# Router logits of a fused adaptive FFN: tokens as the stationary operand, without the copy and the transposing fold

### What does this kernel compute?

```python
x  = x + _L0_ffn_ref(_L0_cond_ref(x, itok_B_0_30, L0_cond_weights), ...)   # cond: out[b] = W[subject[b]].T @ x[b]
# inside _L0_ffn_ref, x is the conditioned input:
base_out = x @ base_W.T + base_b                      # 512 -> 512
logits   = x @ router_W.T + router_b                  # 512 -> 15 (padded to 16 here)
probs    = softmax(logits)
topk_p, topk_i = top_k(probs, 8)                      # weights per expert through expert_map
h        = einsum('btd,erd->bter', x, A)              # 8 experts of rank 16 = 128 rows
lora     = einsum('bter,eor->bto', h * w[..., None], B) * SCALING
return base_out + lora
# second layer: gate/up/down FFN (1376 hidden) with one low-rank adapter per sample, then a dense 512x512
# layer whose outputs are masked by softmax cluster hits; both layers are added to x
```

### Which lines change?

The conditioned tokens become the stationary operand, a block of 128 features by 128 tokens at a time, and the router weights move through: 32 columns (high and rest) against `xc_hi` and 16 columns (high) against `xc_lo`. The result lands with tokens on partitions, 32 sums per block, so ACT's copy, `fold_rt` and the step `turn` go. DVE adds bias and the two groups of sums in two operations where it had one. In the lists DVE's `route` and ACT's exponential now stand at the step `router`, ahead of `up` 7, where they stood behind it.

```diff
 FRONT_STEPS = [("cond", h) for h in range(CONDS)] \
-    + [("router", 0), ("turn", 0), ("probs", 0), ("expand", 0), ("h", 0)] \
+    + [("router", 0), ("probs", 0), ("expand", 0), ("h", 0)] \
...
-        7: ([("cond", 7)], [("router", 0)], [("turn", 0)]),
+        7: ([("cond", 7)], [("router", 0)], []),
...
-        ("first_base", 0), ("router", 0), ("early_h", 0), ("turn", 0), ("early_base", 0), ("early_base", 1),
+        ("first_base", 0), ("router", 0), ("early_h", 0), ("early_base", 0), ("early_base", 1),
...
                     elif step == "router":
-                        act.wait_ge(pe["router"], t.count(1, 1))
-                        copy(logit_t, spare[0:2 * NR, :]).then_inc(spare_free, 1)
-                    elif step == "turn":
                         act.wait_ge(exp_ready, t.count(1, 1))
                         nc.scalar.activation(logit, logit, ACT.Exp).then_inc(exp_done, 1)
...
-                dve.wait_ge(pe["turn"], t.count(1, 1))
-                nc.vector.tensor_tensor(logit, spare[:, 0:BLK * NR].rearrange("p (b n) -> p b n", b=BLK),
-                                        rbias[:].unsqueeze(1).to_broadcast([P, BLK, NR]), ALU.add)\
-                    .then_inc(spare_free, 1)
-                dve.wait_ge(spare_free, t.count(SPARE, USE["turn", 0] + 1))
-                link(nc.vector.tensor_reduce(stat[:, 0, :], logit, AX.X, ALU.max), 1)
+                sums = spare[:, 0:BLK * 2 * NR].rearrange("p (b m n) -> p b m n", b=BLK, m=2)
+                dve.wait_ge(pe["router"], t.count(1, 1))
+                link(nc.vector.tensor_tensor(logit, sums[:, :, 0, :],
+                                             rbias[:].unsqueeze(1).to_broadcast([P, BLK, NR]), ALU.add), 1)
+                nc.vector.tensor_tensor(logit, sums[:, :, 1, :], logit, ALU.add).then_inc(spare_free, 1)
+                dve.wait_ge(spare_free, t.count(SPARE, USE["router", 0] + 1))
+                link(nc.vector.tensor_reduce(stat[:, 0, :], logit, AX.X, ALU.max), 2)
...
                     ten.wait_ge(lo["xc"], t.count(CONDS, CONDS))
-                    for k in range(KD):
-                        mm = product_packed(spare[0:2 * NR, :], rt[:, k, :], chunk3(xc_p, k, 0, N), k == 0, k == KD - 1)
-                elif step == "turn":
-
-                    passed(ten)
                     for b in range(BLK):
-                        mm = nc.tensor.matmul(spare[:, b * NR:(b + 1) * NR], logit_t[:, b * P:(b + 1) * P], fold_rt[:],
-                                              start=True, stop=True)
+                        both = slice(b * 2 * NR, (b + 1) * 2 * NR)
+                        high = slice(b * 2 * NR, b * 2 * NR + NR)
+                        for k in range(KD):
+                            nc.tensor.matmul(spare[:, both], xc_hi[:, k, b * P:(b + 1) * P], rt[:, k, :],
+                                             start=k == 0, stop=False, skip_group_check=True)
+                            mm = nc.tensor.matmul(spare[:, high], xc_lo[:, k, b * P:(b + 1) * P], rt_hi[:, k, :],
+                                                  start=False, stop=k == KD - 1, skip_group_check=True)
```

More of the change, by code:

```diff
@@ L237, in adaln_ffn_kernel @@
         ranks = sb("ranks", [P, 2, N])
-        logit_t = ranks[0:2 * NR, 1, :]
         xc = ranks[:, 0, :].rearrange("p (h k n) -> p h k n", h=2, k=KH)
@@ L259, in adaln_ffn_kernel @@
         ident = sb("ident", [P, P])
-        fold_rt = sb("fold_rt", [2 * NR, NR])
         fold_ct = sb("fold_ct", [2 * CL, CL])
@@ L313, in adaln_ffn_kernel @@
         out_y = [sem(f"out_y{a}") for a in range(2 * KD)]
-        pe = {q: sem("pe_" + q) for q in ("gate", "up", "down", "cond", "router", "turn", "probs", "expand", "h",
+        pe = {q: sem("pe_" + q) for q in ("gate", "up", "down", "cond", "router", "probs", "expand", "h",
                                           "base", "lora", "final", "cluster", "cl_turn", "dense", "hits", "best",
@@ L895, in link @@
                     ins.then_inc(route_step, 1)
-                    dve.wait_ge(route_step, t.count(6, n))
+                    dve.wait_ge(route_step, t.count(7, n))
                     if before_max:
@@ L901, in wide @@
                     return x.unsqueeze(2).to_broadcast([P, BLK, NR])
-                dve.wait_ge(pe["turn"], t.count(1, 1))
-                nc.vector.tensor_tensor(logit, spare[:, 0:BLK * NR].rearrange("p (b n) -> p b n", b=BLK),
-                                        rbias[:].unsqueeze(1).to_broadcast([P, BLK, NR]), ALU.add)\
-                    .then_inc(spare_free, 1)
-                dve.wait_ge(spare_free, t.count(SPARE, USE["turn", 0] + 1))
-                link(nc.vector.tensor_reduce(stat[:, 0, :], logit, AX.X, ALU.max), 1)
+                sums = spare[:, 0:BLK * 2 * NR].rearrange("p (b m n) -> p b m n", b=BLK, m=2)
[5 more added lines that the diff above has]
+                link(nc.vector.tensor_reduce(stat[:, 0, :], logit, AX.X, ALU.max), 2)
                 nc.vector.tensor_tensor(logit, logit, wide(stat[:, 0, :]), ALU.subtract).then_inc(exp_ready, 1)
                 dve.wait_ge(exp_done, t.count(1, 1))
-                link(nc.vector.tensor_reduce(stat[:, 1, :], logit, AX.X, ALU.add), 2)
-                link(nc.vector.reciprocal(stat[:, 2, :], stat[:, 1, :]), 3)
-                link(nc.vector.tensor_tensor(logit, logit, wide(stat[:, 2, :]), ALU.mult), 4, True)
+                link(nc.vector.tensor_reduce(stat[:, 1, :], logit, AX.X, ALU.add), 3)
+                link(nc.vector.reciprocal(stat[:, 2, :], stat[:, 1, :]), 4)
+                link(nc.vector.tensor_tensor(logit, logit, wide(stat[:, 2, :]), ALU.mult), 5, True)
                 for b in range(BLK):
                     last = nc.vector.max(top[:, b, :], logit[:, b, :])
-                link(last, 5, True)
+                link(last, 6, True)
                 for b in range(BLK):
                     last = nc.vector.match_replace(left[:, b, :], top[:, b, :], logit[:, b, :], 0.0)
-                link(last, 6)
+                link(last, 7)
                 twice = [x[:].unsqueeze(2).to_broadcast([P, BLK, 2, QUAD]) for x in (logit_pad, left_pad)]
@@ L972, in serve @@
                             dve.wait_ge(pool_const, 5)
-                            for fold, n in ((fold_rt, NR), (fold_ct, CL)):
-                                nc.vector.tensor_tensor(fold[:], ident[0:2 * n, 0:n], ident[0:2 * n, n:2 * n], ALU.add)
+                            nc.vector.tensor_tensor(fold_ct[:], ident[:, 0:CL], ident[:, CL:], ALU.add)
                             start(nc.vector.tensor_copy(map_f[:], map_i[:]), 3)
@@ L1001, in serve @@
                         minus(xc_place(xc_lo, j), xc_whole(t, j), xc_place(xc_hi, j)).then_inc(lo["xc"], 1)
-                    elif step == "turn":
+                    elif step == "router":
                         route(t)
```

### What does the profiler show before the change?

How to read it: one execution, slowest core, us unless ns; L and a number is a source line. 1 busy time by engine, 2 the same in 40 slices (tenths; PEclk the granted TensorE clock), 3 DMA queues, 4 the chain that set the end, 5 groups by cost and what they waited for, 6 DMA issues and landing times.

```text
span 1346.0 us, 22137 instructions
## 1 busy us (share of the span) xinstructions
PE 1310.5 (97%) x6897; PEld 1117.0 (83%) x6897; DVE 742.5 (55%) x1426; ACT 563.5 (42%) x1048; POOL 233.0 (17%) x256
## 2 busy tenths in 40 slices
PE   6999999999989999999999999999999999999898
PEld 5788888888878888888878888888888888888776
DVE  4556445664456444665456445664456544553775
ACT  3454434553354434553355434543354434442211
POOL 4022111221121211231121311231121111210000
PEclk9999999999999999999999999999999999999999
DMA  4564344533454344533454344533454334530785
GB/s 147 169 196 130 92 119 134 164 96 105 120 151 137 90 123 132 152 114 99 120 156 136 97 124 129 154 107 101 119 165 122 91 108 118 156 120 12 254 260 204
DMA packets 131117, 179.14 MB, mean 133 GB/s; under 512 B 50541, under 2 KB 67566, under 8 KB 128814
## 3 DMA queue, kind: packets, MB, share of 16 engines
q1 hardware_dynamic: 120238, 149.81, 37.1%
q0 software_dynamic: 10752, 27.80, 7.1%
HBM read 152.38 MB, written 25.17 MB: 132 GB/s over the span
## 4 chain that ended last, share of the span: by engine, by line
PE 83%; DVE 5%; DMA 4%; issue 3%; SPq 2%; ACT 2%; POOL 0%; DVEq 0%; ACTq 0%; POOLq 0%
PE bank L1150 26%; PE bank L1151 26%; PE bank L1152 26%; DMA res<-x_cols 1%; DVE da_lo L862 1%; DMA ag_raw<-d_scratch 1%; PE bank L1167 1%; PE bank L1231 1%; ACT da_hi L701 1%; PE bank L1168 1%; DMA out_cols<-w_raw 1%; SPq L448 1%; SPq L447 1%; DVE s L1121 1%; DVE x_lo L862 1%
## 5 line engine op out<-in xcount | busy, mean ns | idle before, releaser
L633 POOL DMA_INDIRECT b_raw<-b_gu,lora_now x176 | 171.6, 975 | 945.3 <-DVE bup_lo L862 883.7
L1150 PE MATMUL bank<-x_hi,wgate_hi 128*128 128x512 f32 x352 | 140.1, 398 | 6.1 <-issue 6.1
L1150 PE MATMUL bank<-act_hi,wdown_hi 128*128 128x512 f32 x352 | 141.6, 402 | 0.0
L1150 PE MATMUL bank<-x_hi,wup_hi 128*128 128x512 f32 x352 | 138.6, 394 | 0.0
L1151 PE MATMUL bank<-x_lo,wgate_hi 128*128 128x512 f32 x352 | 137.8, 392 | 0.0
L1151 PE MATMUL bank<-x_lo,wup_hi 128*128 128x512 f32 x352 | 137.8, 392 | 0.0
L1151 PE MATMUL bank<-act_lo,wdown_hi 128*128 128x512 f32 x352 | 137.6, 391 | 0.0
L1152 PE MATMUL bank<-x_hi,wgate_lo 128*128 128x512 f32 x352 | 137.6, 391 | 0.0
L1152 PE MATMUL bank<-act_hi,wdown_lo 128*128 128x512 f32 x352 | 137.3, 390 | 0.0
L1152 PE MATMUL bank<-x_hi,wup_lo 128*128 128x512 f32 x352 | 137.1, 389 | 0.0
L862 DVE TENSOR_TENSOR wgate_lo<-w_raw,wgate_hi 128x512 fp32r<-128x512 f32 x88 | 60.9, 692 | 128.9 <-ACT wgate_hi L701 128.9
(11 more groups left out here) (236 smaller groups left out, 3178.3 us busy)
## 6 DMA issues: line engine op xcount, KB each, us to landing
w_raw<-w SPq DMA_DIRECT2D x264, 256.0 KB, 2.8
x_raw<-x_rows SPq DMA_DIRECT2D x32, 256.0 KB, 2.7
ag_raw<-a_gu SPq DMA_DIRECT2D x128, 64.0 KB
d_scratch<-d_raw SPq DMA_DIRECT2D x8, 1024.0 KB, 5.7
res<-x_cols SPq DMA_DIRECT2D x30, 256.0 KB, 3.3
x_scratch<-res SPq DMA_DIRECT2D x30, 256.0 KB, 2.1
ad_raw<-a_dn SPq DMA_DIRECT2D x128, 48.0 KB, 1.8
w_raw<-x_scratch SPq DMA_DIRECT2D x24, 256.0 KB, 3.5
```

The costliest lines, as they stand in the source:

```text
L633: nc.gpsimd.indirect_dma_start(b_raw[:, a, w, :], None, b_gu, bass.IndirectOffsetOnAxis(lora_now[:, rows.par, w:w + 1], 0), element_offset ...
L1150: nc.tensor.matmul(out, w[0], x[0], start=first, stop=False, skip_group_check=True)
```

### How fast was the old version?

| | |
|---|---|
| median of 3 runs | 1341.78 us (1340.94 to 1343.08) |
| profiled execution, span from first to last instruction | 1346.0 us (no other time is listed for it) |
| PE busy | 1310.5 us, 97%, 6897 matmuls |
| PE weight loads busy | 1117.0 us, 83% |
| DVE busy | 742.5 us, 55% |
| ACT busy | 563.5 us, 42% |
| DMA engines, hardware queue | 37.1% of 16 engines |
| mean granted TensorE clock | 0.997 |

### What did the forecast say?

PE, busy 97% of the span, was taken to bound the kernel. Bodies +5.1, first tile +3.8 and clock falls +8 made +16.9 us on the profile's 1346.0, or 1358.7 us on the runs' median, range 1349 to 1366.

### Faster or slower?

New time over old: 1.009, so slower.

| | before | after |
|---|---|---|
| median of 6 runs each, us | 1342.94 (1340.94 to 1345.55) | 1356.19 (1354.17 to 1360.79) |
| profiled execution: time, span, us | span 1346.0 | 1356.2, 1354.4 |
| mean granted TensorE clock | 0.997 | 0.989 |

The ratio is 1.009 [1.0067, 1.0113]: the change makes the kernel 13.3 us slower (9 to 15 by the interval).

The account below looks back on a forecast made before the run.

Parts of the forecast that it names:

- The price of a load: Each new router matmul on PE costs its weight load, 0.115 us, whatever its few moving columns.
- The body's term: PE in each of seven loop bodies: new router 3.93 us against 3.20 removed, +0.73 each, +5.1 us in all.
- the rival built on a cheap load: Router on PE: loads run ahead, a pair costs 0.06 us, making the kernel faster, 1335.2 us; chance 0.08.
- The first tile: PE ahead of the loop, at the lower clock: router 6.83 us, then 4.41 for `h` and `base`; +3.8 us.
- Nothing takes this back: Behind the first tile, ACT and DVE follow PE one by one, so its +3.8 us stays in the total.
- The moved `route`: On DVE, `route` ahead of `up` 7's product makes it some 0.3 us late; 7 us of cover, costed at nothing.
- The clock: In the bodies, router loads look idle, so PE's clock falls in 4 of 7, 2.0 us each, +8; chance 0.56.
- clock holds: Behind the body routers, loads count as work or the stretch is too short: no falls, +8.9, 1350.7 us; chance 0.32.
- the wait in its place: `route` ahead of the product makes PE's `up` 8 wait, if 7 us later than worked out; chance 0.04 with other things.

Follow-up runs that it names:

- the second trace of the kernel before: The kernel before, unchanged, run and profiled once more against itself: span 1339.4 us, median 1342.75 us, ratio 1.0002.
- The spread: Against the changed kernel, each body's 32 router matmuls issued two behind each long matmul of `up` 7 until used up: 1346.24 us, ratio 1.0021.
- the halved run: Against the changed kernel, each body's 32 router matmuls cut into 16 ahead of `up` 7 and 16 behind its 512-column matmuls: 1345.58 us, ratio 1.0014.

### Why was the prediction right, point by point?

**The price of a load** was right: 0.112 us for 0.115, in the change, spread between long matmuls, and with four times the columns. The body's term came out at +0.64 for +0.73, and the rival built on a cheap load is gone. The Trainium skill ("TensorE: Matmul & The Clock Gate", Back-to-back issue gap) states about 81 ns for a pair at 128 moving columns; no row of the router here, at 16 to 128 moving columns, shows it.

**The first tile** was right in its router (6.82 us for 6.83) and low behind it: 9 matmuls of `h` ran at the lower pace where I took 8, at 0.43 and not 0.40, so h and the `base` rows took 33.92 - 28.89 = 5.03 for 4.41, and the stretch +4.4 for +3.8. That 0.6 is within what a first tile varies: with the old router untouched its stretch took 8.72, 8.85 and 9.70 us in three traces, with 32 new matmuls 12.68 to 13.60 in seven.

**"Nothing takes this back"** is the step that failed. By that sum the kernel with the new first tile alone should be some 4 us slower; it was not slower at all. I had read the two idle stretches in the middle for the clock only, and not asked what ends them. A change of the code ahead of the loop moves the loop's instructions, and idle time at the returns goes: 2.9 us in the trace of the change, 2.7 with the new first tile alone, 3.0 with 36 idle instructions. Against the second trace of the kernel before the sum is 4.6 + 4.5 + 11.2 - 5.3 = +15.0: first tile, bodies, falls, and the 5.3 lost outside the stretches, of which only the 2.9 at the returns have a cause shown. By the medians 13.3 (9 to 15) was measured.

**The moved `route`** was right: with the move undone the time was the same within what the runs can tell. In the bodies without a fall the product of `up` 7 stands right behind `route`, as forecast, and where the clock fell it waits for PE.

**The clock** was right in kind, and its term mis-sized: falls in 5 bodies for 4, at 1.6 us or 3.2 for 2.0, 11.2 for 8. That excess of 3 us and the 5.3 given back elsewhere, which the prediction had at nothing, work against each other; that 1358.7 stood so close to 1356.2 is in part luck. The spread and the halved run show what the fall is worth: without it the same loads cost 2 to 3 us in all. The "clock holds" rival named 1350.7 for that case; they came to 1346. In their traces the returns are 3.6 and 3.3 us shorter than in the second trace of the kernel before, which is most of the difference.

**The other rivals.** No row of PE waits for DVE ahead of `up` 8 for `route`, so the wait in its place did not come.

What stays open: which part of the program's remaining spread (the start of the first tile alone differed by up to 1.7 us from trace to trace) belongs to a kernel and which to the execution; why the end behind the last body is shorter by 0.9 to 1.2 us in five traces with the longer code; and what decides which bodies keep the clock.

### What carries over to other kernels?

With 16 to 128 moving columns a matmul here cost its weight load, 0.112 us, whatever its columns and whatever long matmul stood beside it: put the wide operand on the moving side, or count loads and not columns. Float32 transposes were the exception, at 0.07. A run of such loads of some 3.5 us inside a dense stream can also lower the clock for what follows; broken in two it did not. And before a gain or a loss of a few microseconds is put down to an edit, see whether the idle issue time at the returns of a loop has changed with the length of the code ahead of it.

### What was not expected of the hardware?

- 36 instructions without work ahead of the loop made the kernel 0.36% faster; the idle stretch six matmuls into the loop (2.79 and 1.69 us) vanished, which makes 3.0 of the 4.3 us between two traces.
- PE's idle stretches at the returns of the loop ended 1.24 to 1.79 us after a 16 KB packet of the queue `instruction` had landed, in 34 of 34 cases.
- A float32 transpose on PE leaves one record where a float32 matmul leaves two, at 0.07 us for 0.115; the stretch with four of them took 0.91 us where that with the fold took 1.54.
- The clock fell in 5 or 6 of 7 bodies that PE's rows show as alike; which of them were spared differed from kernel to kernel.
